# A graph network's node update: the message sum of block b issued ahead of block b-1's products, and half of an outer product moved from VectorE to ScalarE

### Which function is being tuned?

```python
agg = jax.ops.segment_sum(msg, row, num_segments=n)
a0, a1 = agg[:, :64], agg[:, 64:].reshape(n, 32, 3)
xs, xv = node_features[:, :64], node_features[:, 64:].reshape(n, 32, 3)
u0 = jnp.einsum('nu,nv,uvw->nw', xs, a0, Wu_ss) * INV64 \
   + jnp.einsum('nui,nvi,uvw->nw', xv, a1, Wu_vv) * (INV_SQRT3 * INV32)
u1 = jnp.einsum('nu,nvi,uvw->nwi', xs, a1, Wu_sv) * INV_SQRT2048 \
   + jnp.einsum('nui,nv,uvw->nwi', xv, a0, Wu_vs) * INV_SQRT2048
u0 = u0 + xs @ Lu_s * INV8
u1 = u1 + jnp.einsum('nui,uw->nwi', xv, Lu_v) * INV_SQRT32
return node_features + jnp.concatenate([u0, u1.reshape(n, 96)], axis=-1)
```

### What does the change do?

TensorE, ScalarE and VectorE get their loops skewed by one block. TensorE reads block 0, and then, for b from 1, does the halves and y products of b-1, the read of b, and the products of b-1. VectorE does the outer product of b-1, the masks of b, and the update of b-1. ScalarE turns the halves of b-1, makes its part of the outer product, takes block b's sum out, and copies the transposed products of b-1. VectorE makes two of the four pieces of the outer product; ScalarE makes the other two by 32 copies of the sum's 64 columns, each scaled by one column of x. GpSimd starts its outer product when VectorE's two pieces are done. TensorE and VectorE load two registers per block, not three.

```diff
-        def source_regs(eng, b):
+        def source_regs(eng, b, first=False):
             return [eng.value_load(tab_s[0:1, row, ds(b, 1)], min_val=lo, max_val=hi)
-                    for row, lo, hi in ((0, 1, T), (1, 0, 2 * T), (2, 0, T * P))]
+                    for row, lo, hi in ((0, 1, T), (1, 0, 2 * T), (2, 0, T * P))[:3 if first else 2]]
...
 # GpSimd
                         pool.wait_ge(z["zT_ps"], b * NG + NG)
-                        pool.wait_ge(z["ax"], b + 2)
+                        pool.wait_ge(z["z_s"], b * 2 + 2)
...
 # ScalarE
+                    def outer(b):
+                        act.wait_ge(z["zT_ps"], b * NG + 8)
+                        act.sem_inc(go, 1)
+                        for p in (2, 3):
+                            for u in range(16):
+                                last = nc.scalar.activation(
+                                    zs[:, p, S * u:S * u + S].unsqueeze(1), conv_all[:, ds(b, 1), 0:S], ACT.Copy,
+                                    scale=x_all[:, ds(b, 1), 16 * p + u:16 * p + u + 1].rearrange("p o c -> p (o c)"))
+                            last.then_inc(z["z_a"], 1)
...
+                    taken(0)
+                    with act.Fori(1, NB) as b:
+                        turned(b - 1)
+                        outer(b - 1)
+                        taken(b)
+                        products(b - 1)
+                    turned(NB - 1)
+                    outer(NB - 1)
+                    products(NB - 1)
...
 # TensorE
-                                pe.wait_ge(z["z_s"], b * 4 + q // 2 + 1)
+                                done, k = (z["z_s"], q // 2) if q < 4 else (z["z_a"], q // 2 - 2)
+                                pe.wait_ge(done, b * 2 + k + 1)
...
-                        n, base, _ = source_regs(pe, b)
-                        pe.wait_ge(z["axT"], b + 1)
+                    def read(b):
+                        n, base = source_regs(pe, b)
...
+                    read(0)
+                    with pe.Fori(1, NB) as b:
+                        halves(b - 1)
+                        read(b)
+                        products(b - 1)
+                    halves(NB - 1)
+                    products(NB - 1)
...
 # VectorE
-                    n, base, _ = source_regs(dve, b)
-                    dve.wait_ge(z["ax"], b + 1)
+                def read(b):
+                    n, base = source_regs(dve, b)
...
+                def outer(b):
                     dve.wait_ge(z["ax"], b + 2)
-                    for p in range(4):
+                    for p in range(2):
...
+                read(0)
+                with dve.Fori(1, NB) as b:
+                    outer(b - 1)
+                    read(b)
+                    update(b - 1)
+                outer(NB - 1)
+                update(NB - 1)
```

More of the change, by code:

```diff
@@ L322, in gnn_kernel @@
         psem["stored"] = [sem(f"p_stored{k}") for k in range(U)]
-        bsem = {n: sem("b_" + n) for n in ("nid", "agg_ps", "ax", "acc", "out", "axT_ps", "axT", "y_ps", "y_used", "z_s", "z_v", "zT_ps", "zT",
+        bsem = {n: sem("b_" + n) for n in ("nid", "agg_ps", "ax", "acc", "out", "axT_ps", "axT", "y_ps", "y_used", "z_s", "z_a", "z_v", "zT_ps", "zT",
                                            "z_mm", "done")}
@@ L487, in _ @@
                     with sp.Fori(0, NB) as b:
-                        n, base, start = source_regs(sp, b)
+                        n, base, start = source_regs(sp, b, True)
                         with sp.Fori(0, n) as i:
@@ L797, in _, with taken @@
                     z = bsem
-                    with act.Fori(0, NB) as b:
+                    def taken(b):
                         act.wait_ge(z["axT_ps"], b + 1)
@@ L805, in _, with turned @@
                             .then_inc(z["ax"], 1)
+                    def turned(b):
                         act.wait_ge(z["axT_ps"], b + 2)
@@ L808, in _, with products @@
                         nc.scalar.activation(xsT[0:S, 0, :], banks[0][0:S, 0:2 * P], ACT.Copy).then_inc(z["axT"], 1)
+                    def outer(b):
[7 more added lines that the diff above has]
+                            last.then_inc(z["z_a"], 1)
+                    def products(b):
                         for q in range(NG):
@@ L1040, in transposed @@
                         last.then_inc(z["zT_ps"], 1)
-                    with pe.Fori(0, NB) as b:
-                        n, base, _ = source_regs(pe, b)
-                        pe.wait_ge(z["axT"], b + 1)
+                    def read(b):
+                        n, base = source_regs(pe, b)
                         mm(banks[0][:, 256:256 + D], zeros_bf[:, 0:P], zeros_bf[:, 0:D], start=True, stop=False)
@@ L1056, in _, with halves @@
                             .then_inc(z["agg_ps"], 1)
+                    def halves(b):
                         pe.wait_ge(z["ax"], b + 2)
@@ L1286, in bilinear, with cols @@
                 q1 = sems[1]
-                with dve.Fori(0, NB) as b:
-                    def cols(t, c0, n):
-                        return t[:, ds(b, 1), c0:c0 + n].rearrange("p o c -> p (o c)")
-                    n, base, _ = source_regs(dve, b)
-                    dve.wait_ge(z["ax"], b + 1)
+                def cols(t, b, c0, n):
+                    return t[:, ds(b, 1), c0:c0 + n].rearrange("p o c -> p (o c)")
+                def read(b):
+                    n, base = source_regs(dve, b)
                     v.tensor_scalar(node_id[:, :], iota[:, :], blk128[:, ds(b, 1)], None, ALU.add).then_inc(z["nid"], 1)
@@ L1305, in bilinear, with update @@
                                 .then_inc(q1["hot_ready"][a], 1)
+                def outer(b):
                     dve.wait_ge(z["ax"], b + 2)
-                    for p in range(4):
+                    for p in range(2):
                         dve.wait_ge(z["zT_ps"], b * NG + 2 * p + 2)
                         v.tensor_tensor(zs[:, p, :].rearrange("p (u v) -> p u v", v=S),
-                                        cols(x_all, 16 * p, 16).unsqueeze(2).broadcast_to([P, 16, S]),
-                                        cols(conv_all, 0, S).unsqueeze(1).broadcast_to([P, 16, S]), ALU.mult)\
+                                        cols(x_all, b, 16 * p, 16).unsqueeze(2).broadcast_to([P, 16, S]),
+                                        cols(conv_all, b, 0, S).unsqueeze(1).broadcast_to([P, 16, S]), ALU.mult)\
                             .then_inc(z["z_s"], 1)
+                def update(b):
                     dve.wait_ge(z["y_ps"], b + 2)
@@ L1319, in bilinear @@
                                 ps[:, 2048 + 1024 * h:3072 + 1024 * h].rearrange("p (w r) -> p w r", r=V),
-                                cols(by, S + V * i, V).unsqueeze(1).broadcast_to([P, V, V]), ALU.mult)
+                                cols(by, b, S + V * i, V).unsqueeze(1).broadcast_to([P, V, V]), ALU.mult)
                         last.then_inc(z["y_used"] if i == 2 else bil_own, 1)
@@ L1330, in bilinear @@
                         dve.wait_ge(bil_own, b * 7 + (5 if i == 2 else 2 * i + 2))
-                    v.scalar_tensor_tensor(upd[:, 0, :], cols(x_all, 0, D), 2.0, cols(self_all, 0, D), ALU.mult,
+                    v.scalar_tensor_tensor(upd[:, 0, :], cols(x_all, b, 0, D), 2.0, cols(self_all, b, 0, D), ALU.mult,
                                            ALU.add).then_inc(bil_own, 1)
@@ L1336, in bilinear @@
                     dve.wait_ge(z["out"], b + 2)
-                    v.tensor_tensor(cols(x_all, S, 3 * V), upd[:, 0, S:D], upd[:, 1, S:D], ALU.add)\
+                    v.tensor_tensor(cols(x_all, b, S, 3 * V), upd[:, 0, S:D], upd[:, 1, S:D], ALU.add)\
                         .then_inc(bil_own, 1)
-                    v.tensor_tensor(cols(x_all, 0, S), upd[:, 0, 0:S], banks[3][:, P:P + S], ALU.add)\
+                    v.tensor_tensor(cols(x_all, b, 0, S), upd[:, 0, 0:S], banks[3][:, P:P + S], ALU.add)\
                         .then_inc(z["done"], 1)
```

### What did one profiled run look like?

One profiled execution on the slowest core, in us unless ns is written; L12 is line 12 of the kernel. 1 busy time (PEld: TensorE's weight loads), 2 busy tenths in 40 slices (PEclk: granted clock), 3 DMA queues, 4 the chain that ended last, 5 costly groups with the idle time before them and its releaser, 6 DMA issues.

```text
span 5814.3 us, 111276 instructions
## 1 busy us (share of the span) xinstructions
PE 4399.4 (76%) x22963; PEld 2659.7 (46%) x22964; DVE 3041.0 (52%) x7542; ACT 1669.6 (29%) x5267; POOL 3470.6 (60%) x3399
## 2 busy tenths in 40 slices
PE   3788888876666665777777777787888768888887
PEld 2444444445545544455554554333333334545454
DVE  5566665643333333666666666444444444444444
ACT  1333333332222222111111112333333313444443
POOL 0777777717777777222222221677777727777776
PEclk7888988887787777788888787889888969999999
DMA  2232222222222222222222221222222212222222
GB/s 73 71 72 71 72 71 71 72 90 79 80 79 79 80 80 75 77 68 68 61 63 61 66 68 35 64 69 69 69 69 70 69 37 70 70 70 70 70 70 72
DMA packets 317013, 405.64 MB, mean 70 GB/s; under 512 B 124600, under 2 KB 227752, under 8 KB 316856
## 3 DMA queue, kind: packets, MB, share of 16 engines
q0 software_dynamic: 156288, 267.35, 17.4%
q1 hardware_dynamic: 155158, 135.00, 8.7%
q10 hardware_dynamic: 5538, 3.00, 0.2%
HBM read 319.26 MB, written 85.77 MB: 70 GB/s over the span
## 4 chain that ended last, share of the span: by engine, by line
issue 18%; POOL 16%; DVE 11%; DMA 7%; PE 5%; DVEq 2%; SPq 1%; POOLq 1%; ACT 0%; ACTq 0%
POOL gathered L582 16%; DMA gathered<-msgs 4%; DVE ebuf L1310 4%; DMA idx_slot<-in_src_t 3%; DVE upd L1327 3%; PE ps L1051 3%; DVE agg_in L1317 2%; PE ps L880 1%; DVEq L338 1%; DVE attr L1301 1%; PE ps L881 0%; PE ps L934 0%; SPq L435 0%; PE ps L902 0%; SPq L499 0%
## 5 line engine op out<-in xcount | busy, mean ns | idle before, releaser
L582 POOL DMA_INDIRECT gathered<-table,idx_slot x2448 | 2333.4, 953 | 1060.9 <-issue 1050.2
L771 ACT ACTIVATE ebuf<-ps,mask_k 128x96 f32<-128x96 f32 (+1 forms) x3030 | 752.8, 340 | 1050.7 <-PE ps L927 1030.7
L564 POOL DMA_INDIRECT msgs<-gathered,idx_slot x808 | 788.0, 975 | 359.3 <-issue 174.6
L934 PE MATMUL ps<-ebuf 128*128 128x448 f32 (+1 forms) x1512 | 806.1, 617 | 198.2 <-DVE ebuf L1441 84.7
L1465 DVE TENSOR_TENSOR ebuf<-ps,gathered 128x256 f32<-128x256 f32 x606 | 257.1, 424 | 1149.1 <-POOLq L580 1054.8
L916 PE MATMUL ps<-w,hidT 64*128 64x192 f32 (+1 forms) x4872 | 731.3, 365 | 4.4 <-ACT hidT L697 4.4
L613 POOL TENSOR_TENSOR aggT<-x_all,conv_all 128x1024 f32 x75 | 190.2, 2560 | 887.7 <-ACT conv_all L804 887.7
L916 PEld LDWEIGHTS ps<-w,hidT 64*128 64x128 f32 (+1 forms) x4872 | 543.3, 199 | 347.1 <-issue 272.5
L927 PE MATMUL ps<-ebuf 128*32 128x320 f32 x4848 | 464.3, 456 | 253.8 <-DVE ebuf L1475 253.6
L1470 DVE TENSOR_TENSOR ebuf<-ps,gathered 128x384 f32<-128x384 f32 x1212 | 613.1, 547 | 0.0
L908 PE MATMUL ps<-attr,w 128*128 128x256 f32 (+1 forms) x1224 | 529.3, 516 | 39.8 <-DMA attr<-in_a8T 16.4
(11 more groups left out here) (303 smaller groups left out, 5220.0 us busy)
## 6 DMA issues: line engine op xcount, KB each, us to landing
gathered<-msgs SPq DMA_DIRECT2D x244, 322.0 KB, 3.1
gathered<-table,idx_slot POOLq DMA_INDIRECT x2448
ebuf<-table SPq DMA_DIRECT2D x202, 75.0 KB, 1.9
msgs<-gathered,idx_slot POOLq DMA_INDIRECT x808, 2.4
table<-ebuf SPq DMA_DIRECT2D x25, 400.0 KB, 2.3
attr<-in_a16T SPq DMA_DIRECT2D x408, 16.0 KB
attr<-in_a8T SPq DMA_DIRECT2D x408, 8.0 KB
table<-row_out SPq DMA_DIRECT2D x75, 80.0 KB, 1.6
```

The costliest lines, as they stand in the source:

```text
L564: pool.indirect_dma_start(msgs[:, :], bass.IndirectOffsetOnAxis(ap=idx_slot[:, s0:s0 + 1], axis=0), gathered[:, h, j, :], None).then_inc(q ...
L582: pool.indirect_dma_start(gathered[:, h, j, 0:D], None, table[l][:, :], bass.IndirectOffsetOnAxis(ap=idx_slot[:, h * BT + j:h * BT + j + 1 ...
L771: last = nc.scalar.activation(stage[:, a, c1:c1 + V * m].rearrange("p (m c) -> p m c", c=V), win_chunks[:, c0:c0 + step * (m - 1) + 1:step ...
L934: mm(ps_node[:, 0:wagg], s2[:, a, :], stage[:, a, 0:wagg], start=False, stop=False)\
```

### How long did it take before?

| | |
|---|---|
| median of 3 runs | 5814.2 us (5809.68 to 5814.25) |
| the profiled execution's own time | 5816.03 us |
| its span | 5814.3 us |
| TensorE busy | 4399.4 us (76%) |
| VectorE busy | 3041.0 us (52%) |
| ScalarE busy | 1669.6 us (29%) |
| GpSimd busy | 3470.6 us (60%) |
| TensorE's granted clock, mean | 0.85 of full speed |
| 100 us of the loop (2500 to 2600): PE, DVE, ACT, POOL busy | 72.61, 67.21, 14.64, 27.68 us |
| granted clock in the same 100 us | 0.81 |

### What did the forecast say?

VectorE was to bound layer 1's block loop: outer products 5.9, register loads 2.4, read 18.8, products 14.1, additions and statistics 1.5, together 42.7 us, taken as 43. 24 blocks saving 6.8 us each gave 5650 us, range 5585 to 5722.

### Did it help?

New time over old: 0.9538, so faster.

| | before | after |
|---|---|---|
| median | 5814.23 us (5809.68 to 5822.38) | 5547.43 us (5540.56 to 5550.31) |
| ratio | | 0.9538, 95% interval 0.9521 to 0.9554 |
| span of the profiled execution | 5814.3 us | 5548.6 us |
| TensorE, VectorE busy, 2500 to 2600 us | 72.61, 67.21 us | 88.12, 79.19 us |
| granted clock, 2500 to 2600 us | 0.81 | 0.90 |

The place is the one that was meant: the loop over blocks got shorter, and hardly anything else. Its period is read from the outer products. This is line 1354 of the kernel after, what line 1310 was before: duration in ns (min/median/max), first and last start.

A forecast was written before the change was run, and what follows sets the result against it.

The forecast's parts named there:

- The order lets VectorE's update run beside the products alone, and TensorE's wait for it goes: Layer 1's block loop: reading block b's messages before block b-1's products lets VectorE's update run beside those products alone.
- ScalarE's 32 copies make 8.2 us and lie off the path: ScalarE in each block: 32 copies of 64 columns at 256 ns, 8.2 us, inside the read's 19 us.
- the other side of the prediction: Slower case, chance 0.06: copies of 1.2 us each give ScalarE 38 us, a period of about 52 us, 5867 us.
- The new period by VectorE: VectorE's time per block in layer 1's loop, summed to 42.7 us; the forecast took 43 us.
- two outer products 5.9 us: VectorE in each block: its two remaining outer products were to take 5.9 us together.
- the last additions: VectorE at the end of each block: the last additions and statistics, 1.5 us behind the products.
- the forecast gain of 163 us: Layer 1's loop: 24 blocks were each to save 6.8 us, 163 us in all.
- GpSimd, held, may shorten the outer products and lengthen the masks: GpSimd, held until VectorE's outer products are done, runs beside the masks; both effects were called possible, no size given.
- Register loads about 2.4 us on the path: VectorE in each block: register loads were to add about 2.4 us to its period.
- The read 18.8 us: Each block's read of messages: 18.8 us in VectorE's period, paced partly by the DMA bringing the messages.
- Products 14.1 us: Each block's transposes and products, after the read in VectorE's period: 14.1 us.

### Why was the prediction wrong?

The main cause of the 266.8 us is that TensorE waits less for VectorE: for the masks, and for the issue ahead of them, 3.7 us a block where it was 11.6. Two parts of the change bring in most of the time, in about equal shares. The new order of the blocks, with its two register loads, took 121.7 us off by itself. One line in GpSimd's loop, which makes it wait until VectorE's pieces of the outer product are done, took 108.5 us off by itself, in the old order, and 102.8 us on top of the new one. ScalarE's half of the outer product is the small part: 5595.7 us with the two others and 5547.4 us with all, 48 us (42 by the ratios 0.9611 and 0.9538).

Point by point:

- *The order lets VectorE's update run beside the products alone, and TensorE's wait for it goes.* Right for the change as a whole: TensorE's halves begin 0.04 us behind the products, and VectorE's statistics end at 2635.31, inside the next halves and y products. The order does not do it by itself: with the order alone TensorE still waited 8.5 us a block for masks, because 9.5 us of pieces, beside GpSimd, then stood between the update and the masks.
- *ScalarE's 32 copies make 8.2 us and lie off the path.* Right: they took 7.76 us, 0.243 us a copy, and ended 0.6 us behind the y products, long before the sum is out. So the other side of the prediction, 1.2 us a copy and 5867 us, did not come.
- *The new period by VectorE: two outer products 5.9 us, and with register loads, read, products and the last additions 42.7 us in all.* This is the step that failed, at the outer products. The 5.9 us were two pieces at the length that they had with GpSimd beside them. The change takes GpSimd away from there, and two pieces took 2.36 us (1.22 each). The period, a mean over 24 blocks, was 38.8 us, not 42.7 or 43, and the forecast gain of 163 us was 104 us too small.
- *GpSimd, held, may shorten the outer products and lengthen the masks.* The mechanism stood in the prediction, and no price; this is where the missing part lay. The change with this one line taken back took 5632.9 us, 17 us from the forecast of 5650, and its period, from the first start of a piece to the last, less one piece, is (3377.9 - 2.6 - 2363.2) / 24 = 42.2 us, close to the 42.7 that the prediction had summed. So the line is worth some 80 us in the full change (85 by the medians, 77 by the ratios 0.9671 and 0.9538), most of the error of 103 us. These are the pieces of that run:

```profile
L1354 DVE TENSOR_TENSOR ebuf<-x_all,conv_all x50: 1226/2627/3384, 2363.2 to 3377.9; 128x1024 f32 x48, 128x1024 f32<-128x1024 f32 x2
```

- *Register loads about 2.4 us on the path.* Wrong: in the new order they run behind the outer product, and 0.45 us of issue ahead of the pieces is left. With three loads in place of two the kernel took 5543.8 us, no more than with two. In the run without GpSimd held this error was made up for by two that the sum did not have: node_id (0.28 to 2.36 us) and the last addition of 96 columns (0.26 to 1.85 us) also got long beside GpSimd. That its time came so near the forecast is in part luck.
- *The read 18.8 us.* It got longer: from node_id to the end of the last mask it took 20.5 us, because the first masks now have GpSimd beside them.
- *Products 14.1 us.* On TensorE they took 13.0 (2621.16 to 2634.21): the granted clock was 1.00 in this stage, where before it was 0.50 over its first 1.8 us and 0.95 behind them. On VectorE, whose path was summed, the products with the last additions and the statistics took the 15.6 us that the prediction gave them (14.1 + 1.5).

One block of VectorE in the kernel after adds up the measured terms, from the start of the pieces to the start of the next ones at 2635.76:

```profile
2596.97 2.36 DVE L1354 TENSOR_TENSOR ebuf<-x_all,conv_all 128x1024 f32 x2 [0.46 <-issue]
2599.25 0.28 DVE L1335 TENSOR_SCALAR node_id<-iota,blk 128x128 f32<-128x128 f32 x1
...
2619.05 0.69 DVE L1343 TENSOR_TENSOR attr<-gathered,node_id 128x512 f32<-128x512 f32 x1 [0.75 <-DMA gathered<-msgs]
```

The pieces take 2.3 us, node_id and the masks 20.5, the products, additions and statistics 15.6, the issue 0.45: 38.8 us. Against the sum the pieces are 3.6 us shorter and the loads 2.0, and the read is 1.7 us longer.

A hint of the price was there before the run. In the kernel before, GpSimd was at work just while VectorE made its pieces; and an operation of VectorE on as many columns, with one input in PSUM, took 1.21 us:

```profile
2506.13 7.60 POOL L613 TENSOR_TENSOR aggT<-x_all,conv_all 128x1024 f32 x3 [36.04 <-ACT conv_all L804]
2506.18 11.93 DVE L1310 TENSOR_TENSOR ebuf<-x_all,conv_all 128x1024 f32 x4 [2.44 <-ACT conv_all L804]
...
2517.21 3.13 POOL L620 TENSOR_TENSOR aggT<-aggT 128x1024 f32<-128x1024 f32 x1 [0.18 <-POOL aggT L620]
...
2518.03 1.21 DVE L1317 TENSOR_TENSOR agg_in<-ps,conv_all 128x1024 f32<-128x1024 f32 x1
```

Two lengths for the same number of elements are a sign that the longer one may have company. They are no proof, as the inputs differ too, and the short one also ran beside GpSimd; what showed it is the kernel before with GpSimd held until the pieces are done, where they took 1.22 us. With 2.4 us in place of 5.9 the prediction's own sum gives 39.2 us a block, and 24 x 10.6 = 254 us less than before: some 5560 us, an estimate that is near the measured time because the errors in the loads and the read nearly cancel.

That the masks now have GpSimd beside them costs less than the pieces gained. They went from 0.692 to 1.31 us in the mean, but TensorE lost less by it: its own wait for masks still fell from 9.3 to 3.7 us a block. What the change would gain if GpSimd's work ran beside neither was not tried.

The Trainium skill, SBUF — State Buffer, "Who interferes with whom", says that a VectorE instruction with two SBUF inputs contends with a GpSimd instruction that reads SBUF, that whichever starts first holds the shared port for its whole instruction and the other blocks, and that `tensor_scalar` can contend by its two-port modes. The trace of the change without GpSimd held agrees: a sum of 96 columns that needs 0.26 us took 1.85 us, about the 1.9 us that one GpSimd product takes alone, while the sum next to it, with one input in PSUM, kept its 0.21 us.

### What carries over to other kernels?

When a change moves an operation of GpSimd or VectorE, look at what runs beside it before and after, and take an operation's duration from a stretch with the same company; the length of the same shape in a quiet stretch is the other bound. A wait that holds one of the two back may be worth as much as a new order of the loop: it was 108.5 us here for one line. Work that is taken off an engine is worth something only if that engine is waited for: ScalarE's half gave nothing in the old order (5713.6 against 5711.7 us), where VectorE then waited 2.3 us longer for the y products.

### What did the runs show of the hardware?

- Beside GpSimd's reads of SBUF, VectorE's pieces of 1024 columns took 2.93 us (median), alone 1.22; masks of 512 columns took up to 2.83 us, alone 0.69; `node_id` of 128 columns 2.36, alone 0.28. It works both ways: GpSimd's products took 2.56 us beside the pieces, 2.2 in the mean beside the masks, and 1.91 while VectorE waited or did work that takes at most one input from SBUF; such work of VectorE, on 1024 columns with one input in PSUM, kept its 1.21 us beside GpSimd. The 1.91 us are this line of the old order with GpSimd held:

```profile
L613 POOL TENSOR_TENSOR aggT<-x_all,conv_all x75: 1903/1908/1920, 2359.5 to 3458.8; 128x1024 f32 x75
```

- ScalarE's copies, scaled by a column, overlap: each is 333 ns long, and 32 of them take 7.76 us, 243 ns each. The Trainium skill, ScalarE: Activation LUTs, "What ACT_TABLE_LOAD costs", gives 186 ns and 0.833 ns a column, 93 ns more for each pointer operand, and 93 ns of overlap, which makes 332 and 239 ns for 64 columns; the trace agrees.
- TensorE's granted clock was 0.50 of full speed, the lower of its two levels (1.2 of 2.4 GHz), at the start of the read in the kernel before, behind 10 us in which TensorE did almost nothing (0.50 up to 2544, mean 0.59 over the first 7.5 us), and 1.00 later in the read. But it also fell without such a gap: in both kernels it went to 0.50 in the middle of the y products, with TensorE busy all the while (from about 2510 to 2516 before, from 2638 to beyond 2643 after). Before the change the transposes came right behind and ran at 0.50; after it the read does, as these two windows show (start and end, length, PE busy, clock, DMA; the halves and y products, and the first 9.1 us of a read), and the transposes and products run at 1.00:

```profile
2634.25:2642.20 7.95, 7.48 (x10) 0.73 0.00 0
2603.40:2612.50 9.10, 6.78 (x34) 0.79 0.41 109
```
